# 128-node ranges read in 112-row halves, full-height aggregation products, and x split between TensorE and VectorE, in a graph layer on one core

**Trace summary.** The page is one execution under the profiler, slowest core; times in us unless marked ns, Lnnn a source line. Parts: engine busy times, 40 slices in busy tenths (PEclk is TensorE's granted clock), DMA queues, the critical chain, the costliest instruction groups (busy, mean ns, idle before and its releaser), DMA issues.

```text
span 774.1 us, 20254 instructions
## 1 busy us (share of the span) xinstructions
PE 549.5 (71%) x5725; PEld 276.0 (36%) x5820; DVE 694.2 (90%) x2121; ACT 517.4 (67%) x1313; POOL 430.9 (56%) x502
## 2 busy tenths in 40 slices
PE   2788587777787767877777776877777787777431
PEld 1234243333443433433333343444333343433220
DVE  4599789989999999999899898999988999999863
ACT  1464477767777776777677675777767767766755
POOL 7675465656666656666646655666556656652000
PEclk9999899999999999999999998999999999999755
DMA  6258899999999999999999999999999999999884
GB/s 184 66 146 228 239 287 289 306 300 315 291 316 309 318 299 297 298 305 287 304 297 321 292 300 287 292 317 309 286 297 299 313 298 303 321 298 292 271 248 173
DMA packets 175151, 216.78 MB, mean 280 GB/s; under 512 B 25039, under 2 KB 129396, under 8 KB 175031
## 3 DMA queue, kind: packets, MB, share of 16 engines
q1 hardware_dynamic: 133814, 112.04, 52.1%
q10 hardware_dynamic: 28673, 77.64, 26.0%
q0 software_dynamic: 12544, 25.72, 13.7%
HBM read 134.82 MB, written 80.41 MB: 278 GB/s over the span
## 4 chain that ended last, share of the span: by engine, by line
DVE 26%; SPq 26%; DMA 22%; issue 13%; PE 6%; ACT 3%; another core or an unknown queue 2%; ACTq 0%; POOL 0%; DVEq 0%; POOLq 0%
SPq L803 21%; DVE prod L677 10%; DMA xn<-nodes_in 9%; DMA msg_scratch<-mrow 7%; DVE st L606 6%; DVE ha_y L686 5%; DMA ht<-harm_scratch 5%; SPq L793 3%; SPq L814 2%; PE c_ps L537 2%; ACT on L646 2%; PE agg_ps L382 2%; PE mt_ps L590 1%; PE mt_ps L593 1%
## 5 line engine op out<-in xcount | busy, mean ns | idle before, releaser
L499 POOL DMA_INDIRECT xg<-x,src_tab x392 | 407.5, 1039 | 146.0 <-issue 138.7
L646 ACT ACTIVATE on<-ha_y,nmr,rstd 128x128 f32<-128x128 f32 x784 | 322.1, 484 | 148.9 <-DVE nmr L636 116.8
L677 DVE TENSOR_TENSOR prod<-xts,c_ps 128x512 f32<-128x512 f32 x490 | 324.1, 667 | 23.8 <-remote 21.1
L537 PE MATMUL c_ps<-ht,gsel_sb 128*128 128x512 bf16 x395 | 143.6, 401 | 163.5 <-DMA ht<-harm_scratch 87.7
L606 DVE BATCH_NORM_STATS2 st<-ha_y 128x6 f32<-128x128 f32 x784 | 160.2, 274 | 0.0
L686 DVE TENSOR_TENSOR ha_y<-xn,agg_ps 128x1024 f32<-128x1024 f32 x98 | 118.7, 1211 | 18.1 <-DMA xn<-nodes_in 18.0
L552 PE MATMUL agg_ps<-win,mask 64*64 64x128 f32 x3136 | 112.8, 282 | 28.3 <-DVE ha_y L686 28.3
L552 PEld LDWEIGHTS agg_ps<-win,mask 64*64 64x64 f32 x3136 | 88.5, 137 | 113.0 <-issue 113.0
L537 PEld LDWEIGHTS c_ps<-ht,gsel_sb 128*128 128x128 bf16 x490 | 42.7, 98 | 234.1 <-DVE prod L677 112.5
L590 PE MATMUL mt_ps<-prod,w_sb 128*32 128x512 f32 x784 | 117.4, 674 | 1.0 <-DVE prod L677 1.0
L513 POOL TENSOR_TENSOR dloc<-win,node_base 128x8 f32<-128x8 f32 x98 | 20.0, 204 | 176.0 <-DMA win<-msg_scratch 161.4
(11 more groups left out here) (67 smaller groups left out, 220.3 us busy)
## 6 DMA issues: line engine op xcount, KB each, us to landing
win<-msg_scratch SPq DMA_DIRECT2D x784, 64.5 KB
xn<-nodes_in SPq DMA_DIRECT2D x98, 512.0 KB
out<-on ACTq DMA_DIRECT2D x98, 512.0 KB
msg_scratch<-mrow ACTq DMA_DIRECT2D x98, 258.0 KB
xg<-x,src_tab POOLq DMA_INDIRECT x392
ht<-harm_scratch SPq DMA_DIRECT2D x48, 60.0 KB
harm_scratch<-hp SPq DMA_DIRECT2D x6, 250.0 KB
harm_scratch<-hp SPq DMA_DIRECT2D x6, 200.0 KB
```

The lines of the kernel that those rows point to most:

```text
L499: pool.indirect_dma_start(out=xg[:, b, t, :], out_offset=None, in_=x[:, :], in_offset=bass.IndirectOffsetOnAxis(ap=src_tab[:, c:c + 1], ax ...
L537: nc.tensor.matmul(c_ps[c % 3][:, :], gsel_sb[:, c * P:(c + 1) * P], ht[:, s % WINS * QE:(s % WINS + 1) * QE], start=True, stop=True).then ...
L646: last = nc.scalar.activation(ot[:, j, :], yt[:, j, :], ACT.Identity, bias=nmr[:, sl, j:j + 1], scale=rstd[:, sl, j:j + 1])
L677: v.tensor_tensor(prod[:, h, c, :], xts[:, h, :], c_ps[c % 3][:, :], ALU.mult).then_inc(s_prod, 1)
```

**Timings so far.**

| what | value |
|---|---|
| time, median of 3 | 775.57 us |
| profiled execution: time, span | 775.89 us, 774.1 us |
| mean granted TensorE clock, share of full | 0.927 |
| busy share of the span: PE, DVE, ACT, POOL | 71%, 90%, 67%, 56% |
| bytes moved, mean rate | 216.78 MB, 280 GB/s |
| DMA queues, share of 16 engines: loads and others (q1), ScalarE's queue (q10), gathers (q0) | 52.1%, 26.0%, 13.7% |
| chain that ended last: DVE, SyncE's queue, DMA, PE, ACT | 26%, 26%, 22%, 6%, 3% |

**Reference program.**

```python
def ref(x, edge_index, edge_attr, w0, w1, w2, w3, w4):
    i, j = edge_index[0], edge_index[1]
    summand = _tensor_product(x[i], edge_attr, [w0, w1, w2, w3, w4])
    out = jax.ops.segment_sum(summand, j, num_segments=x.shape[0])
    return out / float(np.sqrt(10.0))
def _tensor_product(x1, x2, weights):          # k over the 5 instructions
    ...
    seg = jnp.einsum('uvw,ijk,eui,evj->ewk', weights[k], _W3J[k], x1s, x2s) * _NORM[k]
    out = out.at[:, e:f].add(seg.reshape(E, mo * (2 * lo + 1)))
    ...
x = _layernorm(x + ref(x, stack([src, dst]), edge_attr_9, w0, w1, w2, w3, w4), axis=-1)
```

**Change tried.** Ranges become 128 nodes: each window load brings two halves of 112 rows, one half on partitions 0 to 111 for each tile of 128 nodes, so a block has 4 loads of 224 rows in place of 8 of 128; the mask is 112 x 8 x 128, the aggregation one full 112x128 product for each of 8 tiles, and the histogram has 9 boundaries in place of 17. For tiles 0 to 3 x is added on TensorE (a product with the identity into `agg_ps`) and ScalarE copies the sum out; VectorE adds x for tiles 4 to 7. The coefficient tiles lie in pairs of banks, so two of the five VectorE products become one instruction of 1,024 columns each (c0 with c1, c3 with c4); c3 and c4 are issued ahead of the back-transposes and the aggregation. The node rows `xn` are loaded from ScalarE's queue in place of SyncE's. The gather has eight buffers in place of four, and `m_ps` shares `xt_ps`'s bank.

```diff
@@ -19,17 +19,18 @@
 OT = 8
-WN = 64
+WN = 128
 RT = P // WN
 CN = 64 if RT > 1 else P
 CT = P // CN
-WE = 64
+WE = 112
 NR = P if RT > 1 else WE
 NP = OT * P // WN // 2
 NO = 98
 LAG = 7
 WINS = 4
-PE_TILES = 0
+XB = 8
+PE_TILES = 4
 STORED = 1
@@ -114,9 +115,9 @@
         prev = sb("prev", [P, 1])
-        edges = sb("edges", [P, NB, NO])
-        upto = sb("upto", [P, NB, NO])
-        sel = sb("sel", [P, NB, NO])
+        search = sb("search_on", [P, max(3 * NB * NO, WINS * OT * P)])
+        edges, upto, sel = (search[:, i * NB * NO:(i + 1) * NB * NO].rearrange("p (b o) -> p b o", b=NB)
+                            for i in range(3))
         cut = sb("cut", [P, NB])
@@ -133,7 +134,7 @@
         idx = sb("idx", [P, WINS, QT], I32)
-        xg = sb("xg", [P, WINS, QT, P])
+        xg = sb("xg", [P, XB, QT, P])
         ht = sb("ht", [P, WINS * QE], BF16)
@@ -145,7 +146,7 @@
         y = ha_y[:, 0:WINS * OT * P].rearrange("p (w j f) -> p w j f", w=WINS, j=OT)
-        on = sb("on", [P, WINS, OT, P])
+        on = search[:, 0:WINS * OT * P].rearrange("p (w j d) -> p w j d", w=WINS, j=OT)
         st = sb("st", [P, 2, OT, 6])
@@ -155,10 +156,10 @@
         nmr = sb("nmr", [P, 2, OT])
+        c_ps = [ps(f"c_ps{i}", [P, 2, QE]) for i in range(2)]
+        mt_ps = ps("mt_ps", [P, QE])
         xt_ps = ps("xt_ps", [P, QE])
-        c_ps = [ps(f"c_ps{i}", [P, QE]) for i in range(3)]
-        mt_ps = ps("mt_ps", [P, QE])
-        m_ps = ps("m_ps", [P, QE])
+        m_ps = xt_ps
         agg_ps = ps("agg_ps", [P, OT, P])
@@ -195,7 +196,7 @@
         s_lod = sem("s_lod")
-        s_xg = [sem(f"s_xg{i}") for i in range(WINS)]
+        s_xg = [sem(f"s_xg{i}") for i in range(XB)]
         s_ht = [sem(f"s_ht{i}") for i in range(2)]
@@ -288,7 +289,7 @@
             k, r, first = t // AR, t % AR, t % WINS
-            need(sp, s_coef, 5 * (t - 3) + 5 if t >= WINS else 0)
+            need(sp, s_coef, 3 * (t - 3) + 3 if t >= WINS else 0)
             piece = next(i for i, cols in enumerate(PIECES) if (k + 1) * QE <= cols.stop)
@@ -488,10 +489,10 @@
         def pool_gather(pool, q):
-            b = q % WINS
+            b = q % XB
             if q == 0:
                 pool.wait_ge(s_src, 16)
-            need(pool, s_xt, q + 1 - WINS)
+            need(pool, s_xt, q + 1 - XB)
             if q == E_FULL:
@@ -512,14 +513,15 @@
                                         ALU.subtract).then_inc(s_dl, 1)
-            if q + 3 < NQ:
-                pool_gather(pool, q + 3)
+            if q + XB - 1 < NQ:
+                pool_gather(pool, q + XB - 1)
         def pe_transpose(pe, q0, s):
-            b = s % WINS
-            pe.wait_ge(s_xg[b], turns(q0, s, 16 * QT, WINS))
+            b = (q0 + s) % XB
+            pe.wait_ge(s_xg[b], 16 * QT * ((q0 + s) // XB + 1))
             need(pe, s_xtc, q0 + s)
+            need(pe, s_mc, q0 + s - 2)
             for t in range(QT):
@@ -527,15 +529,18 @@
         def pe_coef(pe, q0, s, blocks):
-            for c in blocks:
-                if c == 2 and (s % WINS) % 2 == 0:
-
-                    m = (q0 + s) // 2
-                    pe.wait_ge(s_ht[m % 2], 16 * (m // 2 + 1) + (16 * (2 * PARTS - 1) if m % 2 == 0 else 0))
-
-                need(pe, s_prod, 5 * (q0 + s) + (-1, 0, -4, 2, 3)[c])
-                nc.tensor.matmul(c_ps[c % 3][:, :], gsel_sb[:, c * P:(c + 1) * P],
-                                 ht[:, s % WINS * QE:(s % WINS + 1) * QE], start=True, stop=True).then_inc(s_coef, 1)
+            q, h = q0 + s, side(s)
+            if blocks[0] == 2 and (s % WINS) % 2 == 0:
+
+                m = q // 2
+                pe.wait_ge(s_ht[m % 2], 16 * (m // 2 + 1) + (16 * (2 * PARTS - 1) if m % 2 == 0 else 0))
+
+            need(pe, s_prod, 3 * q + {2: -1, 0: 0, 3: 1}[blocks[0]])
+            pair = c_ps[1 - h if blocks[0] == 0 else h]
+            for i, c in enumerate(blocks):
+                last = nc.tensor.matmul(pair[:, i, :], gsel_sb[:, c * P:(c + 1) * P],
+                                        ht[:, s % WINS * QE:(s % WINS + 1) * QE], start=True, stop=True)
+            last.then_inc(s_coef, 1)
         def pe_aggregate(pe, o):
@@ -563,27 +568,20 @@
             for j in range(0, PE_TILES, OT // 2):
-                nc.tensor.matmul(agg_ps[:, j:j + OT // 2, :], ident, xn[:, xo + j:xo + j + OT // 2, :], start=True,
-                                 stop=True, skip_group_check=True)
+                end = min(j + OT // 2, PE_TILES)
+                nc.tensor.matmul(agg_ps[:, j:end, :], ident, xn[:, xo + j:xo + end, :], start=True, stop=True,
+                                 skip_group_check=True)
         def pe_slot(pe, q0, s, at, nodes):
             q = q0 + s
             h = side(s)
             node = nodes and exists(at, s - LAG, NO)
             if at + s == 0:
-                pe_coef(pe, 0, 0, (2, 0, 1))
-            if exists(at, s - 2, NQ):
-
-                pe.wait_ge(s_mtc, q - 1)
-                need(pe, s_mc, q - 2)
-                for t in range(QT):
-                    last = nc.tensor.transpose(m_ps[:, t * P:(t + 1) * P], mts[:, t * P:(t + 1) * P], perm)
-                last.then_inc(s_m, 1)
-            if node and PE_TILES:
-                pe_add_x(pe, q - LAG)
+                pe_coef(pe, 0, 0, (2,))
+                pe_coef(pe, 0, 0, (0, 1))
             if exists(at, s - 1, NQ):
-                pe.wait_ge(s_prod, 5 * q)
+                pe.wait_ge(s_prod, 3 * q)
                 need(pe, s_mtc, q - 1)
@@ -593,13 +591,24 @@
                 last.then_inc(s_mt, 1)
-            if node:
-                pe_aggregate(pe, q - LAG)
             if exists(at, s, NQ):
                 pe_coef(pe, q0, s, (3, 4))
+            if exists(at, s - 2, NQ):
+
+                pe.wait_ge(s_mtc, q - 1)
+                need(pe, s_mc, q - 2)
+                pe.wait_ge(s_xtc, min(q + 1, NQ))
+                for t in range(QT):
+                    last = nc.tensor.transpose(m_ps[:, t * P:(t + 1) * P], mts[:, t * P:(t + 1) * P], perm)
+                last.then_inc(s_m, 1)
+            if node:
+                if PE_TILES:
+                    pe_add_x(pe, q - LAG)
+                pe_aggregate(pe, q - LAG)
             if exists(at, s + 1, NQ):
                 pe_transpose(pe, q0, s + 1)
-                pe_coef(pe, q0, s + 1, (2, 0, 1))
+                pe_coef(pe, q0, s + 1, (2,))
+                pe_coef(pe, q0, s + 1, (0, 1))
         def ln_stats(yt, sl, tiles):
@@ -668,13 +677,15 @@
             more, stats = nodes and exists(at, s - LAG + 1, NO), nodes and exists(at, s - LAG - 1, NO)
-            def product(c):
+            def product(c, n):
                 if c == 2:
                     dve.wait_ge(s_xtc, q + 1)
                     need(dve, s_mt, q - 1)
-                dve.wait_ge(s_coef, 5 * q + (2, 3, 1, 4, 5)[c])
-                v.tensor_tensor(prod[:, h, c, :], xts[:, h, :], c_ps[c % 3][:, :], ALU.mult).then_inc(s_prod, 1)
+                dve.wait_ge(s_coef, 3 * q + {2: 1, 0: 2, 3: 3}[c])
+                pair = c_ps[1 - h if c == 0 else h]
+                v.tensor_tensor(prod[:, h, c:c + n, :], xts[:, h, :].unsqueeze(1).to_broadcast([P, n, QE]),
+                                pair[:, 0:n, :], ALU.mult).then_inc(s_prod, 1)
             if stats:
@@ -685,16 +696,14 @@
                                     agg_ps[:, PE_TILES:OT, :], ALU.add).then_inc(s_yv, 1)
-            if edge:
-                product(2)
             if norm:
                 ln_scale(dve, o % 2, o - 2)
             if edge:
-                product(0)
+                product(2, 1)
             if norm:
                 ln_shift(dve, o % 2, o - 2)
             if edge:
-                product(1)
+                product(0, 2)
             if stats:
@@ -702,12 +711,10 @@
                 ln_stats(y[:, y1, :, :], p % 2, range(OT)).then_inc(s_st, 1)
-            if edge:
-                product(3)
             if stats:
                 ln_parts(dve, p % 2, p)
             if edge:
-                product(4)
+                product(3, 2)
             if stats:
@@ -727,7 +734,7 @@
         def act_transposed(act, q0, s):
-            need(act, s_prod, 5 * (q0 + s - 1))
+            need(act, s_prod, 3 * (q0 + s - 1))
             act.wait_ge(s_xt, q0 + s + 1)
@@ -742,6 +749,30 @@
                 ln_std(act, n2)
+            if nodes and exists(at, s - LAG - 1, NO) and PE_TILES:
+
+                p, y1 = o - 1, (o - 1) % WINS
+                need(act, s_norm, p - 3)
+                for j in range(0, PE_TILES, OT // 2):
+                    end = min(j + OT // 2, PE_TILES)
+                    act.wait_ge(s_agg, 2 * p + 1 + j // (OT // 2))
+                    last = nc.scalar.copy(y[:, y1, j:end, :], agg_ps[:, j:end, :])
+                last.then_inc(s_y, 1)
+            if nodes and exists(at, s - LAG + 2, NO):
+
+                xo = (o + 2) % WINS
+                if PE_TILES:
+                    need(act, s_agg, 2 * o - 2)
+                if PE_TILES < OT:
```

(47 more changed lines are left out.)

**Effect.** Run time went down by 3.3%.

The changed kernel takes 750.19 us (median of four runs, 747.1 to 751.24) against 775.96 us before: 0.9666 of it, 95% interval 0.9626 to 0.9706. The profiled execution took 749.58 us, its span is 747.8 us.

The account below looks back on a forecast made before the run. The prediction took DMA engines and VectorE to bound the old slot and TensorE the new one; 775.6 us less 8 us over the slots and 7 us in the prologue gave 760 us, range 736 to 790.

Parts of the forecast that it names:

- SyncE's four loads fewer: Steady slot: SyncE has four loads fewer to issue; no time was given for it.
- set by two resources at once: the DMA engines and VectorE: Steady slot before the change: 7.1 us, set by DMA engines (share 0.99) and VectorE (93.6 of 100 us) together.
- The 0.2 us a slot put down for 66 KB fewer: DMA in each slot: 128 message rows of 516 B fewer, 66 KB at 300 GB/s, save about 0.2 us.
- 0.1 to 0.2 us less: VectorE in each slot: addition, mask and product instructions together take 0.1 to 0.2 us less.
- adding x for four tiles in place of eight: VectorE in each slot: adding x to four tiles in place of eight saves about 0.55 us of 1.21.
- the mask of twice the columns: VectorE in each slot: a mask of 1,024 columns in place of 512 costs about 0.53 us.
- A pair of products made one instruction: VectorE in each slot: two fewer product instructions save 0.1 us each.
- TensorE is the new limit: Steady slot: TensorE takes 6.9 to 7.3 us with its gaps and sets the slot, about 7.05 us.
- The work was sized well: TensorE in each slot: adding x takes 0.9 us; the aggregation goes from 1.11 us to 1.8 to 2.2 us.
- The 8 us saved: Steady stretch: 98 slots, each 0.08 us shorter, save 8 us.
- The prologue ends some 7 us earlier, and the rest follows.: Prologue: 9 boundaries counted in place of 17, two taking about 1.7 us, so it and everything after come some 7 us earlier.

**Why the prediction came out right in time, and what of it was wrong.**

760 us were predicted, in a range of 736 to 790, and 750 us were measured. The direction and the size held, but not the reason: most of the gain came from an engine that the sum did not have.

**The main cause.** SyncE, which issues the loads, was the longest cycle of the kernel before. Its program of one slot, eight window loads with eight addresses read, the node rows and every second slot the attributes, took 6.87 us in two slots read from the trace, without a wait, against 6.74 us of VectorE. The attributes came last and late and TensorE stood for them: 24 of the 86 slots between blocks 4 and 90 were over 7.2 us, and the 86 took 31 us more than at their median. The change issues four loads in place of eight, reads addresses every second slot and takes the node rows off that queue; no slot is over 7.2 us any more, and 90 slots take 29.5 us less. With the node rows alone moved to ScalarE's queue the old kernel took 735.75 us, 41 us less than the unchanged one measured beside it, with the same bytes and the same work on VectorE; with SyncE's old work given back the changed kernel took 789.2 us, with 29 slots over 7.2 us. SyncE's queue held 26% of the chain that ended last, on the page of before; the prediction mentioned SyncE's four loads fewer and gave them no time. The Trainium skill ("DMA: Bandwidth & Descriptors", section "Issuing engines are not separate DMA queues") says that issuing from several engines saves only the sequencer's time, usually small beside the transfer. Here it was not small: one load moved to another issuing engine was worth the 41 us.

**The slot of before "set by two resources at once: the DMA engines and VectorE".** Right for VectorE, which was busy for 100 of 100 us once the node rows were loaded from ScalarE's queue; wrong for the DMA engines. Their busy share of 0.99 at 300 GB/s looked full, but with 128 rows read for a range in place of 112 the changed kernel took 750.35 us at 315 GB/s, against 750.19 us at 304 GB/s, and the old kernel with the node rows loaded from ScalarE's queue ran at 319 GB/s. The share counts the time that packets take; it stayed at 0.99 to 1.01 at all of these rates. The Trainium skill ("Perfetto Trace Analysis", section "Identifying the Most-Contended Engine") calls occupancy of the 16 engines misleading and judges by HBM utilization, the bytes moved against the peak, instead; the trace agrees that the share does not show what room is left. The 0.2 us a slot put down for 66 KB fewer were worth nothing.

**VectorE's work of a slot "0.1 to 0.2 us less".** It grew: the undisturbed slot went from 6.74 to 6.81 us. Counted from each start to the next, adding x for four tiles in place of eight saves 0.53 us and the mask of twice the columns costs 0.53 us: sized well, and they cancel. A pair of products made one instruction saves 0.05 us and not 0.1: what follows a 512-column product starts 0.59 us after it, and what follows a 1,024-column one 1.13 us after it. The durations of 667 and 1210 ns are longer than that, as each instruction overlaps the next. And the statistics take 1.74 us to the next start, where they took 1.56: a product that stood behind them was moved, and what now follows is the step that reads them, ahead of which VectorE idles 0.1 us a slot.

**"TensorE is the new limit", with 6.9 to 7.3 us a slot.** The work was sized well (1.0 us for adding x, 1.95 us for the sums) and TensorE is 97% busy, but it is not the limit: with x added on VectorE for all tiles TensorE fell to 80% and the slot grew by 0.53 us, just what VectorE got. The 8 us saved (98 slots of 0.08 us) were therefore a small number for a wrong reason; 29.5 us came.

**"The prologue ends some 7 us earlier, and the rest follows."** The first product ran 8.3 us earlier, near what was said. The rest did not follow: with eight gather buffers GpSimd issues 13 gather groups of some 5.2 us, in place of 9, ahead of its first subtraction for a window, so VectorE stood 16 us for the first mask and block 0 came 9.5 us later than before. With four buffers the kernel took 732.35 us and block 0 came 5 us earlier than before. So the eight buffers cost 18 us and brought nothing to the steady slots, which took 6.82 us with either.

So the total came near by luck as much as by reasoning: a relief worth 29.5 us was counted as 8, a start counted as 7 us earlier became 9.5 us later, and these two misses of opposite sign nearly cancelled; the end, 6.4 us shorter, was not in the sum. Without the eight buffers the changed kernel (732.35 us) is just 3 us below the old one with one load moved (735.75 us), and their single runs overlap: what the other parts of the change bring beyond SyncE's relief is not clear of the noise.

**What to carry to other kernels.**

An engine that only issues DMAs has a cycle too: where its waits over a steady stretch come to almost nothing (4 of 580 us here), it is a candidate for the limit, and moving one load to another queue is the cheap test. Read the slots one by one before the mean: a median of 6.74 us under a mean of 7.10 us says that the work is not too long but something comes late, and a sum of durations will not find it. A deeper prefetch in an in-order program delays whatever stands behind it in that program, so look at the first use after it.

**What the runs showed of the hardware.**

TensorE's clock fell behind some of the late loads, which made these dearer. In the kernel before TensorE stood 3.76 us for late attributes and went on at 434.79 us. The stretch behind that (window, length, busy us and instructions of PE, PEld, DVE, ACT and POOL, granted clock, DMA share, GB/s):

```profile
435.00:440.00 5.00, 5.00 (x41) 1.68 (x43) 4.17 (x14) 2.29 (x6) 1.65 (x4) 0.66 0.93 259
```

A mean granted clock of 0.66 is a mix of the two levels, 2.4 and 1.2 GHz, and two groups of weight products took 1.87 and 1.94 us there, in place of 1.06 and 1.03 us in an undisturbed slot. The Trainium skill ("TensorE: Matmul & The Clock Gate", section "What's actually happening") has it that the slow clock is the default and activity releases it; the trace agrees, with a granted clock of 1.00 from 430 us until TensorE went on, the fall behind its idle time, and 1.00 again from 440 to 445 us. From 200 to 600 us the mean was 0.95 before and 1.00 in the old kernel with the node rows alone moved, where TensorE was as busy (76 of 100 us against 75): what had gone were its waits for late loads, not its slack. Long slots do not need the slow clock, though: with SyncE's old work given back to the changed kernel they came at a mean granted clock of 0.99.
